# Two-pass graph layer kernel: layer-norm sums and values moved from GpSimd to ScalarE, change of passes and last stores reordered

## What was changed

The layer norm of every job but the last is shared out. GpSimd used to make each row sum by eight halving additions and to do all the arithmetic. Now ScalarE makes the sums as accumulated outputs of activations (a copy for the mean, a square for the variance) and writes the normed values by an activation with scale and bias, twelve activations of 128x128 per job; GpSimd keeps the small 128x4 steps. The two hand over to each other three times per norm, and ScalarE's three steps stand three units apart in its program, from three units after the relu. At the change of passes, second-pass groups that go into the three buffers of the first pass are loaded by ScalarE's queue only after the first pass's last high part, at least five units apart, and second-pass transposes are placed 18 units ahead and no longer 20. The stores of the last but one job move from GpSimd's queue to SyncE's.

```diff
--- before.py
+++ after.py
@@ -27,6 +27,7 @@
 NROOM = 7
 TURN_AHEAD = 12
 FAR_AHEAD = 20
+SECOND_AHEAD = 18
 HI_AHEAD = 5
 LO_AHEAD = 4
 ALONE_AHEAD = 4
@@ -148,6 +149,14 @@
     sum_at = {u + SUM_AT: j for j, u in ends.items()}
     dense_at = {u + DENSE_AT + FIRST_LATER * (j < 2): j for j, u in ends.items()}
     relu_at = {u + RELU_AT + FIRST_LATER * (j < 2): j for j, u in ends.items()}
+    norm_at, at = {}, 0
+    for u in sorted(relu_at)[:-1]:
+        at = max(at + 1, u + 3)
+        for step in range(3):
+            norm_at.setdefault(at, []).append((relu_at[u], step))
+            at += 3
 
     with_part = [j for j, (second, r) in enumerate(jobs) if second and r > 1]
 
@@ -248,17 +257,22 @@
 
 
     loads_at, at = {}, 0
+    last_high = max(u for u in hi_at if u < first_unit[NB])
     for g in groups[len(upper):]:
 
 
         at = max(at + 5, free_at(g)) if taken_over(g) else max(at, free_at(g))
+        if g.second and place[g.n] < NBUF and not before[g.n].second:
+            at = max(at + 5, last_high + 1)
         loads_at.setdefault(at, []).append(g)
     turn_at = {}
     at = -FAR_AHEAD
     for g in groups:
-        far = g.second or g.r <= UPPER_TO
+        far = g.r <= UPPER_TO
         for a, b in g.pieces:
-            at = max(at, g.first - (FAR_AHEAD if far else TURN_AHEAD) + a * len(g.cols))
+            ahead_by = SECOND_AHEAD if g.second else FAR_AHEAD if far else TURN_AHEAD
+            at = max(at, g.first - ahead_by + a * len(g.cols))
             turn_at.setdefault(at, []).append((g, a, b))
 
     a_tiles = adj.rearrange("(S s b i) (C q k) -> S b C q i s k",
@@ -316,6 +330,7 @@
         moments = sb("moments", [P, UT, 2])
         last_rstd = sb("last_rstd", [P, 3, UT])
         rstd = sb("rstd", [P, UT])
+        shift = sb("shift", [P, UT])
 
         sums = ps("sums", [P, 4, B])
         fin = ps("fin", [P, 2, 2, B])
@@ -346,6 +361,13 @@
         z_ready = sem("z_ready")
         x_split = sem("x_split")
         y_stored = sem("y_stored")
+        v_ready = sem("v_ready")
+        sum_done = sem("sum_done")
+        mean_ready = sem("mean_ready")
+        square_done = sem("square_done")
+        rstd_ready = sem("rstd_ready")
+        y_done = sem("y_done")
+        y_ready = sem("y_ready")
         pool_step = sem("pool_step")
         dve_step = sem("dve_step")
         last_whole = sem("last_whole")
@@ -403,25 +425,6 @@
             if jobs[j][0]:
                 return fin[:, j % 2, t // 2, (t % 2) * (D + 1):(t % 2 + 1) * (D + 1)]
             return fin[:, j % 2, 0, t * D:(t + 1) * D]
-        def row_sum(g, step, dst, src):
-            half = D // 2
-            step(g.tensor_tensor(sq[:, :, 0:half], src[:, :, 0:half], src[:, :, half:D], ALU.add))
-            while half > 2:
-                half //= 2
-                step(g.tensor_tensor(sq[:, :, 0:half], sq[:, :, 0:half],
-                                     sq[:, :, half:2 * half], ALU.add))
-            step(g.tensor_tensor(dst, sq[:, :, 0], sq[:, :, 1], ALU.add))
-        def norm(g, step, dst, inv_root):
-            row_sum(g, step, mean[:, :], v)
-            step(g.tensor_scalar(mean[:, :], mean[:, :], 1.0 / D, None, ALU.mult))
-            step(g.tensor_tensor(v[:, :, :], v[:, :, :], wide(mean[:, :]), ALU.subtract))
-            step(g.tensor_tensor(sq[:, :, :], v[:, :, :], v[:, :, :], ALU.mult))
-            row_sum(g, step, var[:, :], sq)
-            step(g.tensor_scalar(var[:, :], var[:, :], 1.0 / D, LN_EPS, ALU.mult, ALU.add))
-            inv_root(step)
-            return g.tensor_tensor(dst, v[:, :, :], wide(rstd[:, :]), ALU.mult)
 
         wide_eps = out_eps[:, :].unsqueeze(2).to_broadcast([P, UT, D])
 
@@ -479,8 +482,12 @@
         def _(sp):
             for g in groups:
                 load_group(sp, g, 0)
+            r = jobs[-2][1]
+            sp.wait_ge(y_ready, 1)
+            for q in range(4):
+                sp.dma_start(out_rows[r // 2, r % 2, q], y[q * Q:(q + 1) * Q]).then_inc(last_stored, 16)
             store_last(sp, 0)
-            sp.wait_ge(last_stored, 64)
+            sp.wait_ge(last_stored, 128)
 
         @block.tensor
         def _(pe):
@@ -591,6 +598,26 @@
                                                 ACT.Relu, scale=scale)
                 last.then_inc(act_done, 1)
 
+            def norm(j, step):
+                if step == 0:
+                    act.wait_ge(v_ready, j + 1)
+                    for t in range(UT):
+                        last = nc.scalar.activation(sq[:, t, :], v[:, t, :], ACT.Copy,
+                                                    accum_out=mean[:, t:t + 1])
+                    last.then_inc(sum_done, 1)
+                elif step == 1:
+                    act.wait_ge(mean_ready, j + 1)
+                    for t in range(UT):
+                        last = nc.scalar.activation(sq[:, t, :], v[:, t, :], ACT.Square,
+                                                    bias=mean[:, t:t + 1], accum_out=var[:, t:t + 1])
+                    last.then_inc(square_done, 1)
+                else:
+                    act.wait_ge(rstd_ready, j + 1)
+                    for t in range(UT):
+                        last = nc.scalar.activation(y[:, t, :], v[:, t, :], ACT.Identity,
+                                                    scale=rstd[:, t:t + 1], bias=shift[:, t:t + 1])
+                    last.then_inc(y_done, 1)
             for g in groups[:len(upper)]:
                 load_group(act, g, 1)
             act.dma_start(w0[:, :], w_agg).then_inc(weights_loaded, 16)
@@ -610,6 +637,8 @@
                     aggregate(sum_at[u])
                 if u in relu_at:
                     relu(relu_at[u])
+                for j, step in norm_at.get(u, []):
+                    norm(j, step)
             store_last(act, 1)
 
         @block.vector
@@ -755,8 +784,18 @@
             pool.wait_ge(gate_step, 3)
             pool.wait_ge(consts_ready, 3)
 
-            def inv_root(step):
+            def norm(j):
+                pool.sem_inc(v_ready, 1)
+                pool.wait_ge(sum_done, j + 1)
+                step(g.tensor_scalar(mean[:, :], mean[:, :], -1.0 / D, None, ALU.mult))
+                pool.sem_inc(mean_ready, 1)
+                pool.wait_ge(square_done, j + 1)
+                step(g.tensor_scalar(var[:, :], var[:, :], 1.0 / D, LN_EPS, ALU.mult, ALU.add))
                 step(g.tensor_tensor(rstd[:, :], var[:, :], minus_half[:, :], ALU.pow))
+                step(g.tensor_tensor(shift[:, :], mean[:, :], rstd[:, :], ALU.mult))
+                pool.sem_inc(rstd_ready, 1)
+                pool.wait_ge(y_done, j + 1)
 
             def split_x(c, a, b):
                 part = slice(a, b)
@@ -788,7 +827,7 @@
                 pool.wait_ge(act_done, j + 1)
                 step(g.tensor_tensor(v[:, :, :], v[:, :, :], act_out[:, :, :], ALU.add))
                 pool.sem_inc(act_read, 1)
-                step(norm(g, step, y[:, :, :], inv_root))
+                norm(j)
                 step(g.tensor_copy(x1_last[:, r], y[:, :, D - 1]))
                 step(g.memset(y[:, :, D - 1:D], 1.0))
 
@@ -825,7 +864,11 @@
                 pool.sem_inc(act_read, 1)
                 if stored[0]:
                     pool.wait_ge(y_stored, stored[0])
-                step(norm(g, step, y[:, :, :], inv_root))
+                norm(j)
+                if j == NJ - 2:
+                    pool.sem_inc(y_ready, 1)
+                    return
                 for q in range(4):
                     pool.dma_start(out_rows[r // 2, r % 2, q], y[q * Q:(q + 1) * Q]).then_inc(y_stored, 16)
                 stored[0] += 64
```

## The computation

```python
def reference(x, adj, w, W_agg, weight):            # x: 8192x128, adj: 8192x8192, f32
    agg = relu((adj @ x) @ W_agg)
    s = sigmoid(w)[:, None]
    x = layernorm(x + s * agg + (1.0 - s) * x)      # over the 128 features, eps 1e-5
    adj_norm = adj / adj.sum(axis=1, keepdims=True)
    out = relu(adj_norm @ (x @ weight)) + 1e-4
    return layernorm(x + out)
```

## Baseline

| what | us |
|---|---|
| time, median of 3 runs (range) | 1646.76 (1646.68 to 1650.91) |
| profiled execution: its time, its span | 1648.38, 1646.6 |
| TensorE (PE) busy | 1598.4 (97%) |
| VectorE (DVE) busy | 1397.4 (85%) |
| GpSimd (POOL) busy | 668.7 (41%) |
| ScalarE (ACT) busy | 445.9 (27%) |
| GpSimd's 310 additions of the norms' row sums (L412) | 128.3, 414 ns each |

### Profiler output for the unedited kernel

One profiled execution on the slowest core, in us unless ns is written; L12 is line 12 of the kernel. 1 busy time (PEld: TensorE's weight loads), 2 busy tenths in 40 slices (PEclk: granted clock), 3 DMA queues, 4 the chain that ended last, 5 costly groups with the idle time before them and its releaser, 6 DMA issues.

```text
span 1646.6 us, 16395 instructions
## 1 busy us (share of the span) xinstructions
PE 1598.4 (97%) x5610; PEld 1038.6 (63%) x5610; DVE 1397.4 (85%) x853; ACT 445.9 (27%) x551; POOL 668.7 (41%) x961
## 2 busy tenths in 40 slices
PE   6999999999999999999999999999899999999996
PEld 2344565766677777677777777887455555555553
DVE  5667898998899978988898989889598889989894
ACT  0000232332333333333333433342112112212221
POOL 4004745045062332505050505056317455755575
PEclk9999999999999999999999999999999999999998
DMA  9999999999899498888787777779999999999990
GB/s 300 326 328 348 307 294 288 265 273 262 237 255 266 126 243 201 238 214 243 204 218 207 203 205 209 180 186 252 304 345 348 328 340 351 347 351 349 347 295 20
DMA packets 450817, 436.54 MB, mean 265 GB/s; under 512 B 29296, under 2 KB 447984, under 8 KB 450736
## 3 DMA queue, kind: packets, MB, share of 16 engines
q1 hardware_dynamic: 222560, 212.00, 46.3%
q10 hardware_dynamic: 222992, 212.19, 44.4%
q0 software_dynamic: 5184, 11.31, 2.0%
HBM read 427.52 MB, written 7.86 MB: 264 GB/s over the span
## 4 chain that ended last, share of the span: by engine, by line
PE 81%; DVE 9%; DMA 5%; ACTq 3%; ACT 1%; issue 0%; SPq 0%; DVEq 0%
PE sums L488 80%; DMA a_full<-adj 4%; DVE a_full L623 3%; DVE a_lo L628 3%; ACTq L450 3%; PE fin L544 2%; DVE in_x_hi L623 1%; DMA in_z_lo<-adj 1%; DVE in_z_lo L623 1%; DVE x_hi L628 1%; ACT a_hi L561 0%; ACTq L455 0%; DVE z_hi L628 0%; DVE in_z_hi L623 0%; ACT act_out L590 0%
## 5 line engine op out<-in xcount | busy, mean ns | idle before, releaser
L623 DVE STREAM_TRANSPOSE a_full<-a_full 128x2048 f32<-128x2048 f32 (+1 forms) x262 | 589.1, 2257 | 81.2 <-DMA a_full<-adj 81.0
L488 PE MATMUL sums<-a_full,x_full 128*128 128x512 f32 x872 | 389.7, 595 | 17.6 <-DVE a_full L623 17.6
L561 ACT ACTIVATE a_hi<-a_full 128x1024 fp32r<-128x1024 f32 x194 | 200.9, 1054 | 469.0 <-PE sums L488 252.3
L628 DVE TENSOR_TENSOR a_lo<-a_full,a_hi 128x1024 fp32r<-128x1024 f32 x194 | 258.1, 1343 | 64.3 <-ACT a_hi L561 63.9
L488 PEld LDWEIGHTS sums<-a_full,x_full 128*128 128x128 f32 x872 | 165.1, 191 | 203.2 <-issue 191.3
L488 PE MATMUL sums<-a_lo,x_hi 128*128 128x512 f32 x532 | 214.0, 402 | 0.2 <-DVE a_lo L628 0.2
L784 POOL DMA_DIRECT2D partial<-part x14 | 9.2, 660 | 486.4 <-ACT part L576 485.8
L488 PE MATMUL sums<-a_lo,z_hi 128*128 128x512 f32 x476 | 191.5, 402 | 4.9 <-DVE a_lo L628 4.8
L488 PE MATMUL sums<-a_hi,z_lo 128*128 128x512 f32 x440 | 192.2, 437 | 0.0
L488 PE MATMUL sums<-a_hi,z_hi 128*128 128x512 f32 x440 | 173.1, 393 | 0.0
L488 PE MATMUL sums<-a_hi,x_lo 128*128 128x512 f32 x384 | 164.4, 428 | 4.4 <-ACT a_hi L561 4.4
(11 more groups left out here) (113 smaller groups left out, 2166.2 us busy)
## 6 DMA issues: line engine op xcount, KB each, us to landing
a_full<-adj SPq DMA_DIRECT2D x516, 256.0 KB, 7.7
a_full<-adj ACTq DMA_DIRECT2D x516, 256.0 KB, 8.5
in_z_hi<-adj SPq DMA_DIRECT2D x100, 256.0 KB, 9.9
in_z_hi<-adj ACTq DMA_DIRECT2D x100, 256.0 KB, 10.9
in_z_lo<-adj SPq DMA_DIRECT2D x96, 256.0 KB, 9.8
in_z_lo<-adj ACTq DMA_DIRECT2D x96, 256.0 KB, 10.8
in_x_hi<-adj SPq DMA_DIRECT2D x84, 256.0 KB, 11.2
in_x_hi<-adj ACTq DMA_DIRECT2D x84, 256.0 KB, 12.0
```

What stands on the lines that cost most here:

```text
L488: return nc.tensor.matmul(dst, left, right, start=start, stop=False, skip_group_check=True)
L561: nc.scalar.activation(high_of(pair), pair_of(room(unit.group), unit), ACT.Copy).then_inc(hi_done, 1)
L623: nc.vector.transpose(piece, piece).then_inc(turned, 1)
L628: nc.vector.tensor_tensor(pair_of(room(unit.group, low=True), unit), pair_of(room(unit.group), unit), high_of(pair).bitcast(F32), ALU.subtract
```

## A guess before measuring

The prediction took TensorE, busy 97% of the span, to bound the kernel. It subtracted 9 us for the change of passes, with the added ScalarE work nearly all hidden: 1646.8 - 9 = 1637.8 us, predicted as 1638, range 1629 to 1649.

## Measured

New time over old: 1.028, so slower.

The changed kernel takes 1693.76 us (median; 1692.99 to 1695.39), beside 1647.8 us for the kernel before in the same runs: a ratio of 1.028 with a 95% interval of 1.0268 to 1.0293. The profiled execution spans 1692.2 us (1646.6 before).

What follows compares the result with a forecast made beforehand.

Steps and rivals of the forecast that it cites:

- high parts are made five to nine units ahead, so I expect nearly all of it to be hidden: ScalarE's queue: some 107 us of added activations, and its in-order waits for GpSimd, would hardly delay TensorE.
- The clock: Stretch from 1100 to 1200 us: TensorE's granted clock averages 0.95; staying up would be worth about another 5 us.
- The price of the activations: ScalarE: twelve more activations for each of 31 row blocks, at 1.15 us for four, 3.5 us a block, some 107 us.
- gain of 9 us at the change of passes: Change of passes: up to 8.4 us of idle time plus 5 us of clock, 13.4 us, of which two thirds were counted.
- The end: End of the kernel: VectorE's last norm and the last stores stay as long as they were.
- the two waits at the change of passes: TensorE's waits for a low part, 3.7 us, and a high part, 4.4 us, should mostly go.
- The way to a slower kernel that was named: ScalarE held at norm steps, high and low parts late; TensorE loses 0.6 us a block, 18.6 us: about 1656 us.
- The chance of a slower kernel, 0.13: Whole kernel: slower 0.13, beside 0.69 for faster by over 0.3% and 0.18 for within 0.3%.

## Looking back

### Why the prediction was wrong

The forecast was 1638 us, faster by some 9 us; the kernel took 1693.76 us, 2.8% more than the 1647.8 us of before.

**The main cause.** In the second pass ScalarE reaches its norm steps before GpSimd has done its part and waits there in program order, so that the high parts behind come late and TensorE, which bounds the kernel, stops for them. That cost 47 us in the second pass. With the second pass's steps placed later in ScalarE's program and nothing else altered, the kernel took 1653.3 us. With the second pass's norms on GpSimd, and on ScalarE equal activations at the early places that wait for no other engine, it took 1660.5 us. In the traces the second pass, from its first relu to its last, took 395.1 us before, 442.3 us in the changed kernel and 399.1 us with the later steps, at the same ScalarE work in the last two (152.0 and 150.9 us busy). Between these two, the waits of ScalarE's norm steps for GpSimd in the second pass fell from 84.7 to 29.0 us, and VectorE's waits for high parts from 101.4 to 52.9 us.

**The step that failed: "high parts are made five to nine units ahead, so I expect nearly all of it to be hidden".** Looking ahead in the program is a reserve only while the engine is not itself held. ScalarE stood up to 8.39 us at one norm step; the first high part behind this stop came so late that TensorE stood 5.16 us, and the high parts after it waited behind load issues (6.84 us for four). Such issues held ScalarE in the kernel before too, 7.06 us for six early in the second pass, without stopping TensorE; what is new is the stop ahead of them. TensorE's waits for the high part went from one of 4.4 us to ten, 26.2 us in all. The longest stops come where a short job follows a long one: GpSimd waits for the store of the first norm (6.29 us in the trace) before it lets ScalarE begin the second. That wait was in the kernel before too, 7.5 us in all, but only GpSimd stood in it, which had time; the change carried it over to an engine that feeds TensorE. The PSUM page of the Trainium skill (PSUM — Partial Sum Buffer, Engine vs sequencer instructions) says that ScalarE's queue is strictly first in, first out. The trace agrees: behind the 8.39 us stop come, in the order of the program, the steps, the issues and the high part.

**The clock.** The forecast let the granted clock gain 5 us at the change of passes. It did rise there, from 0.95 to 0.98, but in the second pass it fell with the new idle time: the same 1179 products took 412.5 us at a mean clock of 0.96, before 393.2 us at 1.00. Of the 47.2 us lost there, 28.0 are idle time of TensorE and 19.2 are slower products; a mean of 0.96 means that a part of the stretch ran at 1.2 GHz, the rest at 2.4. One of the falls can be followed: TensorE stood 5.16 us until 1264.14, and the clock was 1.00 from 1250 to 1260 us, 0.66 from 1260 to 1270, and 1.00 from 1270 to 1280. TensorE: Matmul & The Clock Gate of the Trainium skill (What's actually happening) describes the gate as throttled by default and released by activity. The traces agree: the fall to 0.66 lies at the stop, and with the later steps TensorE was idle only 4.6 us in the second pass, and its clock there was 1.00.

**The price of the activations.** They were counted at the relu's 1.15 us for four, 3.5 us per job. ScalarE's busy time grew by 137.8 us over 31 norms, which is 4.4 us each and not 3.5. The sum steps also read an accumulator, 187 ns each, and the last step took 482 ns per activation; the single durations, 4 x (297 + 187 + 389 + 187 + 482) ns = 6.2 us per job, partly overlap. As work this mattered little: equal activations without waits in the second pass added 4.9 us to the kernel's time (1660.5 us for 1655.6).

**The first pass.** The forecast hid its norms too. With the second pass's norms on GpSimd and the first pass's on ScalarE the kernel took 1655.6 us, with all on GpSimd 1645.5 us: 10.1 us for the first pass. Whether wait or work makes these was not tried, and stays open.

**The change of passes and the last stores.** The forecast's gain of 9 us at the change of passes was too large: with all norms on GpSimd, and only the reordering and the moved stores kept, the kernel took 1645.5 us for 1648.4 before, 2.9 us less (ratio 0.9973, interval 0.996 to 0.9985). The end, said to stay as long as it was, won 3.0 us in that kernel's trace, and 4.5 in the changed kernel, where 10.1 us and not 14.6 lie behind the last relu. In that trace the two waits at the change of passes shrank as forecast: the longest wait of TensorE for a high part was 1.2 us for 4.4, that for a low part 1.9 for 3.7. The change of passes won 3.3 us there and the second pass took 3.7 more, but this execution was the slowest of ten, and up to the last relu but one of the first pass, with the same instructions, it was already 4.0 us behind the kernel before. So that the change of passes itself shortened the kernel is not shown.

**The way to a slower kernel that was named** was this mechanism: held norm steps, late high parts, late low parts. Its price, 0.6 us per block, was too small by far: 47.2 us over the 15 norms that ScalarE shares in the second pass are 3.1 us each. The chance of a slower kernel, 0.13, was too low for a wait that the text itself had seen and put at nothing in its sum.

**What stays open.** How much of the cost is the wait for stores, and how much the other work of GpSimd that ScalarE waits for, was not taken apart. Late loads are not seen to stop anything by themselves: in the second pass VectorE waited for no load and TensorE for no transposed tile, before or after the change.

### What to carry to other kernels

Before work goes from an idle engine to one that feeds the bottleneck, price the places where the new steps wait for other engines, not only their busy time: on an engine that works in order, each wait stops everything behind it, load issues included. Put such a step in the program where its input is surely ready, behind the stores that its producer waits for; here later places for the second pass's steps, and nothing else, were worth 40 us. A wait that was harmless on the idle engine must be looked up and priced again when a handover passes it on.

### What the runs showed of the hardware that was not expected

Short gaps of TensorE came with a loss beyond their length: 28.0 us more idle time in the second pass, in waits of at most 5.2 us, with 19.2 us of slower products at a mean clock of 0.96, while the kernel with the later steps, idle 4.6 us there, kept 1.00. An activation with an accumulated sum shows as two instructions, the activation and a read of the accumulator of 187 ns, which in the timeline partly overlap. The activation with scale and bias per partition took 482 ns on 128x128, the plain copy with a sum 297 ns.
